# Two chained attentions: weighting by 512-column products, and another order of the steps around them

**Trace summary.** The page is one execution under the profiler, slowest core; times in us unless marked ns, Lnnn a source line. Parts: engine busy times, 40 slices in busy tenths (PEclk is TensorE's granted clock), DMA queues, the critical chain, the costliest instruction groups (busy, mean ns, idle before and its releaser), DMA issues. The chain is left out here.

```text
span 2150.4 us, 88177 instructions
## 1 busy us (share of the span) xinstructions
PE 1910.5 (89%) x33566; PEld 1402.2 (65%) x33566; DVE 1268.5 (59%) x5543; ACT 1091.0 (51%) x4105; POOL 374.6 (17%) x1398
## 2 busy tenths in 40 slices
PE   7877898998998989989878898989899999999877
PEld 4234364464645546455546798989898988889776
DVE  6444373544735447364242677777777777777666
ACT  0342635546365463645534465656555555555544
POOL 3000000000000000000000333333333333333335
PEclk7778999999999999999989697979798888979556
DMA  5122203122041320302123000000000000000002
GB/s 199 55 63 69 69 17 103 52 69 85 2 111 43 79 75 11 108 22 72 67 59 104 2 1 0 0 0 0 0 0 0 0 0 0 0 0 0 0 0 79
DMA packets 103535, 86.89 MB, mean 40 GB/s; under 512 B 15616, under 2 KB 90496, under 8 KB 103440
## 3 DMA queue, kind: packets, MB, share of 16 engines
q1 hardware_dynamic: 101392, 84.38, 13.6%
q10 hardware_dynamic: 1664, 1.18, 0.2%
q0 software_dynamic: 384, 0.01, 0.0%
HBM read 60.20 MB, written 21.00 MB: 38 GB/s over the span
## 5 line engine op out<-in xcount | busy, mean ns | idle before, releaser
L1224 PE MATMUL bank_pair_A<-moving,rep 128*128 128x16 f16 x8192 | 328.8, 172 | 69.2 <-ACT bank_pair_C L1307 40.7
L1224 PEld LDWEIGHTS bank_pair_A<-moving,rep 128*128 128x128 f16 x8192 | 268.8, 99 | 107.1 <-DVE moving L1449 80.7
L1224 PE MATMUL bank_pair_C<-moving,rep 128*128 128x16 f16 x8192 | 321.8, 171 | 0.0
L1224 PE MATMUL bank_pair_B<-moving,rep 128*128 128x16 f16 x8192 | 321.7, 171 | 0.0
L1224 PEld LDWEIGHTS bank_pair_C<-moving,rep 128*128 128x128 f16 x8192 | 266.3, 99 | 0.0
L1224 PEld LDWEIGHTS bank_pair_B<-moving,rep 128*128 128x128 f16 x8192 | 266.3, 99 | 0.0
L1316 ACT ACTIVATE r_gate<-r_pre 128x8 f32<-128x8 f32 (+1 forms) x512 | 110.4, 216 | 292.7 <-DVE r_pre L1409 255.7
L1211 PE MATMUL bank_pair_D<-x_part,w_in 128*128 128x256 f16 x1536 | 208.1, 283 | 8.1 <-ACT gi_rz L1344 5.5
L1104 POOL TENSOR_TENSOR x<-x,w_in 128x512 f32<-128x512 f32 x8 | 10.2, 1274 | 1001.2 <-DMA w_in<-w_in 1001.2
L1011 DVE TENSOR_REDUCE head_max<-bank_pair_A 128x2 f32<-128x1024 f32 x128 | 155.9, 1218 | 48.3 <-PE bank_pair_A L556 48.0
L1409 DVE TENSOR_REDUCE r_pre<-bank_pair_A 128x8 f32<-128x16 f32 (+1 forms) x512 | 97.8, 191 | 138.3 <-PE bank_pair_A L1224 120.1
(11 more groups left out here) (240 smaller groups left out, 3559.0 us busy)
## 6 DMA issues: line engine op xcount, KB each, us to landing
rep<-parts SPq DMA_DIRECT2D x256, 64.0 KB
parts<-parts SPq DMA_DIRECT2D x48, 256.0 KB, 2.1
q_rep<-parts SPq DMA_DIRECT2D x32, 256.0 KB, 4.6
k_rep<-parts SPq DMA_DIRECT2D x64, 128.0 KB, 2.8
w_in<-in_x_dram SPq DMA_DIRECT2D x8, 512.0 KB, 4.4
x<-in_x_dram SPq DMA_DIRECT2D x8, 512.0 KB, 4.2
parts<-parts SPq DMA_DIRECT2D x32, 128.0 KB, 2.6
out_dram<-res SPq DMA_DIRECT2D x16, 256.0 KB, 2.1
```

The costliest lines, as they stand in the source:

```text
L1224: last = nc.tensor.matmul(ps[part][:, o:o + 2 * B], w[:, k, (first + c) * P:(first + c) * P + P], moving[:, k, :, :].rearrange("p s b -> p ...
```

**Timings so far.**

| what | value |
|---|---|
| median of 3 runs | 2149.78 us (2148.2 to 2150.49) |
| profiled execution: its own time, and its span | 2152.25 us, 2150.4 us |
| TensorE matmuls busy | 1910.5 us (89%) |
| VectorE busy | 1268.5 us (59%) |
| ScalarE busy | 1091.0 us (51%) |
| GpSimd busy | 374.6 us (17%) |
| mean granted clock of TensorE | 0.868 |
| first attention's weighting, L587, 2048 matmul records | 166.0 us busy, mean 397 ns |
| first attention's exponentials, L804, 128x1024, 256 of them | 261.9 us busy, means 1025 and 1021 ns |
| first attention's maxima, L1011, 256 of them | 311.5 us busy, means 1218 and 1216 ns |

**Task.**

```python
# x (8, 256, 512), cond (8, 512); 16 heads in both attentions; all in float32
# first attention: channels are 256 (head width 16), tokens are 512
Q, K, V = proj(Wq), proj(Wk), proj(Wv)              # einsum('oc,bct->bto')
att = einsum('bhqd,bhkd->bhqk', Q, K) / sqrt(16) + b
att = softmax(att * m + (1 - m) * NEG_INF)          # m: mask from cond
x = x + einsum('bhqk,bhkd->bhqd', att, V)           # back to (B, C, T)
# second attention: tokens are 256, channels 512 (head width 32)
xn = rms_norm(x) * (1 + scale) + shift              # scale, shift from cond
q, k, v = split(xn @ W_qkv);  q, k = rms_norm(q), rms_norm(k)
o = softmax(q k^T * 32 ** -0.5) @ v
x = x + (o + o @ W_out)
# then a GRU over the 256 tokens (W_ih, W_hh), and a block attention
x = x + gru(x);  x = x + block_attention(x)
```

**Modification.**

- Weighting: instead of one step for each round (four products of 256 columns), one step for each two rounds (four products of 512 columns), issued after the odd round.
- The seam from `ATTEND` to `BESIDE`: the last inverse and the last y product become steps of `BESIDE`, behind two maxima; the V copy and the issue of the DMAs that move the last y stand behind the first exponential of the second attention, and the remaining maxima behind its scores instead of ahead of them.
- Projection of Q one round earlier; the subtraction for the low half of K on VectorE two rounds later than the high half on ScalarE.
- The second attention of the last two elements takes its scores, and that of the last element its maxima, in turn from the four banks of A and B.
- The split of W_ih: ScalarE's half ahead of the last V projection, VectorE's half behind the maxima of `LONE`.

```diff
+        spare_bank = [pA[:, 0, :], pA[:, 1, :], pB[:, 0, :], pB[:, 1, :]]
+        W0 = U0 // 2
+        def max1_banks(e):
+            return [pD[:, n, :] for n in range(2)] if e + 1 < B else spare_bank
+        def scores1_bank(e, h):
+            return score1_bank[h] if e + 2 < B else spare_bank[h % 4]
...
                 for n in range(NC * NC):
-                    at(1 + n, ("q", n))
+                    at(n, ("q", n))
                 at(5, ("q_split", 0))
...
-                at(12, ("k_split", 0))
+                at(12, ("k_hi", 0))
+                at(14, ("k_lo", 0))
...
             for u in range(U0):
                 yield "st", u
                 yield from extra.get(u, ())
-                if u >= 2:
-                    yield "pv", u - 2
-                    if (u - 2) % (2 * DC) == 2 * DC - 1:
-                        yield "sums", (u - 2) // (2 * DC)
-            yield "pv", U0 - 2
-            yield "pv", U0 - 1
+                if u % 2 == 1 and u >= 3:
+                    yield "pv", u // 2 - 1
+                    if u // 2 % DC == 0:
+                        yield "sums", u // 2 // DC - 1
+            yield "pv", W0 - 1
             yield "sums", G - 1
...
+            yield from maxes(2)
+            yield "inv", G - 1
+            yield "y", G - 1
             for h in range(H):
+                yield "score1", h
+                if h == 0:
+                    yield "v_aug", 0
+                    yield "y_move", 0
                 yield from maxes(1)
-                yield "score1", h
...
-            yield from rest_order(free, 1)
+            yield from rest_order(free, 1 if with_max else 0)
...
             for j in range(4):
-                    last = nc.tensor.matmul(pC[32 * j:32 * j + 32, g % 2, queries], v_aug[:, kc, 4 * g + j, :],
-                                            probs[u // 2 % 2][:, j, queries],
-                                            start=(u % (2 * DC) == 0), stop=(kc == DC - 1), skip_group_check=True)
+                    last = nc.tensor.matmul(pC[32 * j:32 * j + 32, g % 2, :], v_aug[:, kc, 4 * g + j, :], probs[w % 2][:, j, :],
+                                            start=(kc == 0), stop=(kc == DC - 1), skip_group_check=True)
...
             def scores1(e, h):
...
+                elif h >= 4:
+                    pe.wait_ge(exp1_ok, e * H + (h - 3))
+                elif h == 0:
+                    pe.wait_ge(exp_ok, B * U0)
+                    pe.wait_ge(s1_max, e * H + H)
...
             for b in range(B):
                 steps(ATTEND[b], b, b - 1)
-                inverse(b, G - 1)
-                if b + 1 < B:
-                    v_part(b + 1)
-                move_last_y(b)
                 steps(BESIDE[b], b, b - 1)
-            split_w_ih()
             steps(LONE, None, B - 1)
```

More of the change, by code:

```diff
@@ L330, in finish_order @@
                     yield "norm", 0
-            yield from maxes(1)
             yield "inv1", G - 2
@@ L347, in finish_order @@
             yield from maxes(1)
-            yield from rest_order(free, 1)
+            yield from rest_order(free, 1 if with_max else 0)
         def first_order():
             free = iter(range(U0))
-            for u in islice(free, 6):
+            yield "max", next(free)
+            yield "max", next(free)
+            yield "inv", G - 1
+            yield "y", G - 1
+            yield "v_aug", 0
+            yield "y_move", 0
+            for u in islice(free, 5):
                 yield "max", u
@@ L378, in rest_order @@
                 yield "row", 0
+            if per_chunk == 0:
+                yield "w_ih_hi", 0
             yield from (("v", n) for n in range(DC * NC))
@@ L386, in lone_order @@
             yield "row1", 0
+            yield "w_ih_lo", 0
             for h in range(H):
@@ L577, in scores, with weigh @@
                 last.then_inc(st_ps, 1)
-            def weigh(b, u):
-                g, kc, queries = unit(u)
-                if u == 0:
+            def weigh(b, w):
+                g, kc = w // DC, w % DC
+                if w == 0:
                     pe.wait_ge(v_ok, b + 1)
-                pe.wait_ge(exp_ok, b * U0 + (u + 1))
-                if u % (2 * DC) == 0 and g >= 2:
+                pe.wait_ge(exp_ok, b * U0 + (2 * w + 2))
+                if kc == 0 and g >= 2:
                     pe.wait_ge(y_ok, b * G + (g - 1))
                 for j in range(4):
-                    last = nc.tensor.matmul(pC[32 * j:32 * j + 32, g % 2, queries], v_aug[:, kc, 4 * g + j, :],
-                                            probs[u // 2 % 2][:, j, queries],
-                                            start=(u % (2 * DC) == 0), stop=(kc == DC - 1), skip_group_check=True)
+                    last = nc.tensor.matmul(pC[32 * j:32 * j + 32, g % 2, :], v_aug[:, kc, 4 * g + j, :], probs[w % 2][:, j, :],
+                                            start=(kc == 0), stop=(kc == DC - 1), skip_group_check=True)
                 last.then_inc(pv_ps, 1)
@@ L594, in tokens @@
                 pe.wait_ge(xn_ok, e * 2 + 2)
-                if e == 0:
-                    pe.wait_ge(y_ok, G)
+                if e == 0 or e == B - 1:
+                    pe.wait_ge(y_ok, e * G + G)
                 else:
@@ L638, in max1_scores @@
             def max1_scores(e, h):
+                banks = max1_banks(e)
                 if h == 0:
                     pe.wait_ge(ld_rep1, e * 128 + 128)
-                    pe.wait_ge(v1_ok, e + 1)
+                    if e + 1 < B:
+                        pe.wait_ge(v1_ok, e + 1)
+                    else:
+                        pe.wait_ge(exp1_ok, e * H)
                     if e + 2 < B:
@@ L645, in max1_scores @@
                     pe.wait_ge(ld_rep1_end, e * 64 + 64)
-                if h >= 2:
-                    pe.wait_ge(s1_max, e * H + (h - 1))
+                if h >= len(banks):
+                    pe.wait_ge(s1_max, e * H + (h + 1 - len(banks)))
                 for qc in range(NC):
-                    last = nc.tensor.matmul(pD[:, h % 2, qc * N:qc * N + N], q1_rep[:, h, qc * P:qc * P + P], k1_rep[:, h, :],
+                    last = nc.tensor.matmul(banks[h % len(banks)][:, qc * N:qc * N + N], q1_rep[:, h, qc * P:qc * P + P], k1_rep[:, h, :],
                                             start=(qc == 0), stop=(qc == NC - 1), skip_group_check=True)
@@ L659, in scores1 @@
                     pe.wait_ge(max1_ok, e + 1)
-                if h == 0:
-                    if e + 1 < B:
+                if e + 2 < B:
+                    if h == 0:
                         pe.wait_ge(y_ok, (e + 1) * G + 3)
-                    else:
[L664 to L670, removed]
+                    elif h == 1:
+                        pe.wait_ge(exp1_ok, e * H + 1)
+                    elif h == 2:
+                        pe.wait_ge(y_ok, (e + 1) * G + 4)
+                    else:
+                        pe.wait_ge(exp1_ok, e * H + (h - 1))
+                elif h >= 4:
[3 more added lines that the diff above has]
+                    pe.wait_ge(s1_max, e * H + H)
                 for kc in range(NC):
-                    o = score1_bank[h][:, kc * N:kc * N + N]
+                    o = scores1_bank(e, h)[:, kc * N:kc * N + N]
                     nc.tensor.matmul(o, k1_rep[:, h, kc * P:kc * P + P], q1_rep[:, h, :],
@@ L788, in v_part @@
                 if b >= 1:
-                    act.wait_ge(pv_ps, b * U0)
+                    act.wait_ge(pv_ps, b * W0)
                 nc.scalar.activation(v_aug[:, :, :, 0:DH0], (pD if b >= 1 else pC)[:, :, :].rearrange("p a (b h d) -> p (a b) h d", b=2, d=DH0),
@@ L802, in exponent @@
                 if u >= 4:
-                    act.wait_ge(pv_ps, b * U0 + (u - 3))
+                    act.wait_ge(pv_ps, b * W0 + (u // 2 - 1))
                 nc.scalar.activation(probs[u // 2 % 2][:, :, u % 2 * N:u % 2 * N + N],
@@ L865, in exponent1 @@
                 if h == 0:
-                    act.wait_ge(pv_ps, min(e + 2, B) * U0)
+                    act.wait_ge(pv_ps, min(e + 2, B) * W0)
                 if h >= 8 and h % 4 == 0:
                     act.wait_ge(pv1_ps, e * G + (h // 4 - 1))
-                nc.scalar.activation(probs[(h // 4) % 2][:, h % 4, :], score1_bank[h], ACT.Exp, scale=LOGIT1).then_inc(exp1_ok, 1)
+                nc.scalar.activation(probs[(h // 4) % 2][:, h % 4, :], scores1_bank(e, h), ACT.Exp, scale=LOGIT1).then_inc(exp1_ok, 1)
             def inverse1(e, g):
@@ L887, in steps @@
                         q_parts(b + 1)
-                    elif kind == "k_split":
+                    elif kind == "k_hi":
                         k_part(b + 1)
+                    elif kind == "v_aug":
+                        if b + 1 < B:
+                            v_part(b + 1)
+                    elif kind == "y_move":
+                        move_last_y(b)
+                    elif kind == "w_ih_hi":
+                        split_w_ih()
                     elif kind == "row":
```

(13 more changed lines are left out.)

**Predicted.** The prediction took TensorE to set the first attention's pace. Weighting 10, seam 17, Q and K 3 and end 9 made 39 us off 2149.8, so 2111 us, expected between 2096 and 2130.

**Outcome.** The kernel now needs 2.3% less time.

| | before | after |
|---|---|---|
| median of 4 runs | 2148.99 us (2147.41 to 2150.49) | 2099.32 us (2096.19 to 2102.83) |
| ratio of after to before, 95% interval | | 0.9769 (0.9752 to 0.9787) |
| profiled execution, its time / span | 2152.25 / 2150.4 us | 2096.19 / 2094.3 us |
| mean granted clock | 0.868 | 0.880 |

A forecast was written before the change was run, and what follows sets the result against it.

The forecast's parts named there:

- Seam, forecast 17 us: End of a batch's attention: TensorE's 35.5 us in ten waits for the second attention's first exponential; about half comes back, 17 us.
- forecast as a help: Seam: the new order fills in products for maxima; no size of its own within the 17 us.
- Weighting by 512 columns, forecast 10 us: First attention: 0.97 us replaces 1.14 us, one 0.10 us switch dropped; 22 to 35 us over 128 pairs, 10 booked.
- took a part off: First attention: second score round waits for an exponential, an inverse of 1.3 us shows; 10 us booked of 22 to 35.
- Q and K, forecast 3 us of gain from the earlier Q: K's projection waits 6.9 us in all for Q's low half; starting Q one round earlier gives 3 us.
- TensorE busy nearly without a gap: First attention: TensorE sets the pace, and ScalarE's exponentials, 1.02 us each, leave little room behind it.
- End, forecast 9 us: Kernel's end: moving the W_ih split gives 5 us, four banks in the last rounds about 4 more.
- the split's place: End: first lone maximum waits behind 6.76 us of W_ih split on VectorE; moving the split brings 5 us back.

**Why the kernel became 2.3% faster, and where the forecast was right and wrong.**

The change made the kernel 49.7 us faster (2148.99 to 2099.32 us, ratio 0.9769). **The main cause is the seam between the two attentions: ScalarE now runs the first exponential of the second attention before the V copy and the issue of four DMAs, and TensorE waits far less for it.** It is the largest of the change's five parts, about a third of the whole. With the whole seam put back the kernel lost 17.8 us (2118.3 us), with only the copy and the issues put back ahead of that exponential 20.9 us (2122.2 us). TensorE's wait for these exponentials is 35.5 us in all before, 12.2 us after, and 33.2 and 30.3 us in those two kernels.

Point by point:

- **Seam, forecast 17 us: right in mechanism, and in size within the interval.** The forecast named the wait for the first exponential, which stood behind the V copy and the issue of four DMAs, and also said that the second exponential would still be held, so that half comes back. The trace after has the first exponential right behind the inverse and the second 4.1 us later (507.75 and 511.89). The wait shrank by 23.3 us, and the whole seam put back cost 17.8 ± 5.5 us. The two maxima that the change put ahead of the inverse were forecast as a help. They give none of it alone: with only the copy and the issues put back ahead of the exponential, and these maxima left in place, everything was lost. The clock was not in the forecast: over 7.5 us at the second attention's first scores it was 0.54 to 0.77 in each of six seams before, and 1.00 in four of the six after.
- **Weighting by 512 columns, forecast 10 us: right within the interval.** Putting the 256-column weighting back cost 6.2 ± 5.8 us. A pair of rounds went from 2.22 to 1.97 us, as priced. The stages show 13 us gained in rounds 8 to 15 and 24 to 31 and 7 us given back in rounds 0 to 7 and 16 to 23. The forecast took a part off because the second scores of a pair and the inverse would be held by exponentials. That holds for rounds 16 to 23, 2.0 us. For rounds 0 to 7 the traces name something else: a longer wait for the low half of Q, and behind it a fallen clock in three elements, 4.7 of the 5.0 us.
- **Q and K, forecast 3 us of gain from the earlier Q: wrong in sign.** The step that failed is "Q starts one round earlier: 3 us". The wait for Q's low half was taken to shrink by an earlier start, but ScalarE's half of the split had not moved from round 5. Q's first product now stands ahead of round 1's scores and waits for the copy of the second attention's V, and ScalarE, late by that from its second exponential on, is still late by 0.92 us at round 8. The wait for the low half grew from 6.9 to 9.9 us in all, 1.5 us of it by Q's place. With Q a round later again the kernel takes 2087.9 us: the step costs 13.8 ± 6.2 us, 11.0 us of it seen in rounds 0 to 7, and 4.7 of those by the clock.
- **The low half of K, not in the sum at all: missed.** The forecast began with TensorE busy nearly without a gap. In rounds 8 to 15 it was not: VectorE reached the subtraction for the low half of K while ScalarE had not yet written the high half, stood, and let ready maxima wait. TensorE waited over 2 us and its clock fell. With this one step put back, rounds 8 to 15 take 14.5 us more; in that stage the changed kernel gains 20.5 us, the most of any. The timed runs bear out less, 4.7 ± 6.3 us, which is not clear of zero. Rows of the kernel before show it:

```profile
497.01 1.23 DVE L946 TENSOR_TENSOR parts<-kf,parts 128x1024 f16<-128x1024 f32 x1 [3.91 <-ACT parts L783]
```
```profile
498.89 0.39 PE L649 MATMUL bank_pair_D<-k_rep,q_rep 128*128 128x256 f16 x2 [2.26 <-DVE head_max L1035]
```

- **End, forecast 9 us: right within the interval, though the split's place gave 4.1 us and not 5.** Put back, the four banks and the place of the W_ih split cost 12.0 ± 6.7 us. The lone maxima start 5.0 us after the copy of the second attention's V and not 9.1 us; what holds them now is a DMA that brings K, 4.4 us.

The five parts taken out one at a time give 4.7 + 6.2 + 17.8 + 12.0 - 13.8 = 26.9 us of the 49.7. All five differences use the same four runs of the changed kernel, whose ratio is known to 0.18% or 4 us, so an error there counts five times. The stages of the traces are closer: outside rounds 0 to 7 the five parts add up to 63 us, and the change gained 62 there. In rounds 0 to 7 the five parts sum to a loss of 18 us and the change lost 7.6, chiefly for two reasons. The same fallen clock goes away with Q late and also with the narrow weighting, so that its 4.7 us are counted twice. And the wide weighting gives 0.5 us an element there only with Q late (13.32 to 12.83 us), with Q early nothing (13.76 and 13.75 us at full clock). How far the 22.8 us missing in the timed sum are this overlap and how far the shared error stays open.

So the total came near the forecast partly by luck. Two errors had opposite signs: the missed gain of the low half of K, and the earlier Q, forecast at +3 and measured at -13.8 us.

**What to carry to other kernels.**

Each engine walks its list of steps in order, and in this kernel a step's place mattered more than its length. Look for the step that waits for a slower partner while ready work stands behind it, and move that one behind the ready work, alone. Moving a producer earlier gained nothing here, as the next link of its chain stayed where it was; it pushed the work in between. Price a wait on TensorE with what follows it: here a wait of 1.7 us cost another 1.6 us by the clock in three of six elements.

**What the runs showed of the hardware.**

The clock's fall is not a fixed function of the code. In the changed kernel six elements have the same rounds 0 to 7 with waits of 0.77 and 1.65 us. Three take 13.75 us at a granted clock of 1.00, three 15.33 us at 0.89; eight wide products behind the wait take 1.07 us in the first and 1.94 us in the second, so they run at 1.2 and not at 2.4 GHz. With Q projected a round later the waits are 0.33 and 1.41 us, and all six took 12.83 us. Yet at the seam of that same kernel the clock fell in two of six elements with the same wait of 1.40 us, so the length of the last wait alone does not decide it. The Trainium skill, "TensorE: Matmul & The Clock Gate", What's actually happening, says that the default state is throttled and activity releases it, and that the hardware's watch runs freely beside the kernel. The trace agrees with the second as far as it goes: in the same code the clock fell only in some elements. It agrees with the first in that all eight falls of the changed kernel behind 200 us and up to the recurrence come in a wait of 1.4 us or more or within 3 us behind one. But near its start the clock stayed at 0.50 for 51.2 us, although TensorE had 42.1 us of products there, most of them in short groups with waits of 0.2 to 0.5 us for VectorE between (columns: PE, PEld, DVE, ACT, POOL busy, PEclk, DMA share, GB/s):

```profile
28.19:79.39 51.20, 42.11 (x98) 10.87 (x98) 38.59 (x39) 2.23 (x3) 0.00 (x0) 0.50 0.42 147
```

The issue of four DMAs held ScalarE for 2.46 us, 0.6 us each: as long as two of its 128x1024 exponentials (1.02 us each) and more.
